# Routing rewritten around raw rows, block 1 reordered, and ScalarE's part in the combines

## The edit

- Layer 0's routing transposes the raw rows X and makes logits from them with a router matrix that holds the norm's weight (RWN); the logits are scaled by the row's inverse root mean square afterwards. The squares are summed on ScalarE, which also writes the normalised rows; the norm's weight is applied to the gathered rows in the tile pipeline. In turn 1 the combine of turn 0 and the routing are in one block and overlap by quarters, and turn 0's bn_stats over X are gone.
- The logits are made with the rows as the stationary operand, straight into the layout of tokens on partitions; before they were made with experts on partitions and transposed.
- The two choices are found by maxima over 8 experts instead of 8 x 8 comparisons; running sums over tiles are made by 15 more small matmuls instead of steps on VectorE; the one-hot matrices are compared in 16-bit with tables held in SBUF, the tile dimension innermost.
- A scatter waits for the one two before it; rows of unused places go to two spare rows instead of one.
- In the two combines ahead of a layer norm (layer 0's turn 1 and layer 1) ScalarE multiplies the first choice by its weight, VectorE adds the rest, and ScalarE applies the norm.
- Attention block 1 gets new orders on all engines; K and V are projected one turn later, two products of the context one turn earlier; the mask matmuls of the first two maxima passes write 256 columns instead of 512, and a mask copy on VectorE ahead of the block is gone.

```diff
@@ -240,7 +240,10 @@
     R, name = g.banks, ("U", b, n)
     R.wait_free(pe, name, half)
     for r in (2 * half, 2 * half + 1):
-        if n < KC:
+        if n < KC and not g.padded:
+            pe.matmul(R.strip(name, r).rearrange("p (e k) -> p e k", e=2)[:, :, P:S], g.IDENTB[:], g.HIDB[:].unsqueeze(1).broadcast_to([P, 2, P]),
+                      start=True, stop=False, skip_group_check=True)
+        elif n < KC:
...
-            last = pe.matmul(R.bank(("lg", b))[0:E, :], g.RW[:, c, :], g.ZNT[:, c, BT * P * b:BT * P * (b + 1)], start=(c == 0), stop=(c == KC - 1))
...
+        w = g.RWN if layer == 0 else g.RW
+        for t in range(BT * b, BT * (b + 1)):
+            for c in range(KC):
+                last = pe.matmul(R.bank(("lt",))[:, E * t:E * (t + 1)], g.ZNT[:, c, P * t:P * (t + 1)], w[:, c, :], start=(c == 0), stop=(c == KC - 1))
+        if b == BLOCKS - 1:
+            R.filled(last, ("lt",))
...
+    def copy_transposed(eng, b, c):
+        R.wait_full(eng, ("zT", b, c))
+        dst, src = g.ZNT[:, c, BT * P * b:BT * P * (b + 1)], R.bank(("zT", b, c))
+        R.drained(eng.activation(dst, src, ACT.Copy) if layer or turn or c == 0 else eng.tensor_copy(dst, src), ("zT", b, c))
+
+    def top_two(dve, step):
+
+        order_of = order.unsqueeze(1).broadcast_to(each)
+        step(dve.scalar_tensor_tensor(g.RANK[:], g.LOGIT[:], 0.0, order_of, ALU.is_equal, ALU.mult))
+        step(dve.tensor_reduce(g.TOP[:], g.RANK[:], AX.X, ALU.max))
+        step(dve.tensor_tensor(g.CHOSEN[:, 0, :, :], g.RANK[:], spread(g.TOP[:]), ALU.is_equal))
+        step(dve.scalar_tensor_tensor(g.LEFT[:], g.CHOSEN[:, 0, :, :], -BIG, g.LOGIT[:], ALU.mult, ALU.add))
+        step(dve.tensor_reduce(g.TOP[:], g.LEFT[:], AX.X, ALU.max))
+        step(dve.tensor_tensor(g.RANK[:], g.LEFT[:], spread(g.TOP[:]), ALU.is_equal))
+        step(dve.tensor_tensor(g.RANK[:], g.RANK[:], order_of, ALU.mult))
+        step(dve.tensor_reduce(g.TOP[:], g.RANK[:], AX.X, ALU.max))
+        step(dve.tensor_tensor(g.CHOSEN[:, 1, :, :], g.RANK[:], spread(g.TOP[:]), ALU.is_equal))
+        dve.tensor_tensor(g.BOTH[:], g.CHOSEN[:, 0, :, :], g.CHOSEN[:, 1, :, :], ALU.add).then_inc(g.chosen_ready, 1)
+
+    def chosen_sums(dve, step):
+
+        dve.wait_ge(g.scores_exp, k)
+        step(dve.tensor_reduce(g.TMAX[:], g.SCORE[:], AX.X, ALU.add))
+        step(dve.tensor_tensor(g.PAIRS[:], g.SCORE[:].unsqueeze(1).broadcast_to(pairs), g.CHOSEN[:], ALU.mult))
+        step(dve.tensor_reduce(g.SUMS[:], g.PAIRS[:], AX.X, ALU.add))
...
-        src = g.TOTAL
-        for n, by in enumerate((1, 2, 4, 8)):
-            dst = g.RUN[n % 2]
-            step(dve.tensor_copy(dst[:, 0:by, :], src[:, 0:by, :]))
-            yield
-            step(dve.tensor_tensor(dst[:, by:NT, :], src[:, by:NT, :], src[:, 0:NT - by, :], ALU.add))
-            yield
-            src = dst
...
+        step(dve.tensor_tensor(g.UPTO[:], upto, g.TILE[:].unsqueeze(1).broadcast_to([P, E, E]), ALU.mult))
-        step(dve.tensor_tensor(g.PLACE[:], g.PLACE[:], g.TOTAL[:], ALU.subtract))
+        step(dve.tensor_reduce(g.CUM[:], g.UPTO[:], AX.X, ALU.add))
...
+        dve.wait_ge(g.tables_ready, layer + 1)
         for n in range(2):
-            wide = [P, NT, TILES]
-            step(dve.tensor_tensor(g.OJ[:, n, :, :], tile_number.unsqueeze(1).broadcast_to(wide), g.PJ[:, n, :].unsqueeze(2).broadcast_to(wide), ALU.is_equal))
+            wide = [P, TILES, NT]
+            step(dve.tensor_tensor(g.OJ[:, n, :, :], g.TILEN[:], g.PJH[:, n, :].unsqueeze(1).broadcast_to(wide), ALU.is_equal))
             yield
-            step(dve.tensor_tensor(g.OJ[:, n, :, :], g.OJ[:, n, :, :], token[:, n, :].unsqueeze(2).broadcast_to(wide), ALU.mult))
+            step(dve.tensor_tensor(g.OJ[:, n, :, :], g.OJ[:, n, :, :], g.TOKEN[:].unsqueeze(1).broadcast_to(wide), ALU.mult))
             yield
-            wide = [P, NT, P]
-            dve.tensor_tensor(g.OS[:, n, :, :], row_number.unsqueeze(1).broadcast_to(wide), g.PS[:, n, :].unsqueeze(2).broadcast_to(wide), ALU.is_equal).then_inc(g.onehot_ready, 1)
+            wide = [P, P, NT]
+            dve.tensor_tensor(g.OS[:, n, :, :], g.ROWN[:], g.PSH[:, n, :].unsqueeze(1).broadcast_to(wide), ALU.is_equal).then_inc(g.onehot_ready, 1)
...
-        for n in range(2):
-            last = pe.matmul(R.bank(("count",))[:, NT * E * n:NT * E * (n + 1)], g.TRIB[:, n, :], both, start=True, stop=True)
+        bank = R.bank(("count",))
+        pe.matmul(bank[:, NT * E:2 * NT * E], g.TRIB[:, 1, :], both, start=True, stop=True)
+        pe.matmul(bank[:, 0:NT * E], g.TRIB[:, 0, :], both, start=True, stop=True)
+        for by in range(1, NT):
+            last = pe.matmul(bank[:, E * by:NT * E], g.TRIB[:, 1, :], both[:, 0:E * (NT - by)], start=False, stop=True, skip_group_check=True)
...
+            if turn:
+                token_loads(sp, g, 0)
...
+                for b in range(BLOCKS):
+                    tiles = slice(BT * b, BT * (b + 1))
+                    pool.wait_ge(g.squares_ready, (k - 1) * BLOCKS + b + 1)
+                    pool.tensor_tensor(g.TRSTD[:, tiles], g.SQ[:, tiles], g.TPOW[:, tiles], ALU.pow).then_inc(g.rms_ready, 1)
+            if first_load:
+                pool.wait_ge(g.router_loaded, (4 if layer == 0 else 8) * 16)
+                pool.tensor_copy(g.TOKEN[:], token)
+                pool.tensor_copy(g.TILEN[:], tile_number.unsqueeze(2).broadcast_to([P, TILES, NT]))
+                pool.tensor_copy(g.ROWN[:], row_number.unsqueeze(2).broadcast_to([P, P, NT])).then_inc(g.tables_ready, 1)
+            if layer == 0 and turn == 0:
+
+                pool.tensor_copy(g.X0[:], X[:]).then_inc(g.residual_ready, 1)
+            elif layer == 0:
+                for b in range(BLOCKS):
+                    tiles = slice(BT * b, BT * (b + 1))
+
+                    pool.wait_ge(g.zn_ready, (k - 1) * BLOCKS + b + 1)
+                    pool.tensor_tensor(X[:, tiles, :], X[:, tiles, :], g.X0[:, tiles, :], ALU.add).then_inc(g.residual_ready, 1)
...
+                if turn:
+                    act.wait_ge(g.g_used, b + 1)
+                if layer == 0:
+                    for t in range(BT * b, BT * (b + 1)):
+                        last = act.activation(g.ZN[:, t, :], X[:, t, :], ACT.Square, scale=D ** -0.5, accum_out=g.SQ[:, t:t + 1])
+                    last.then_inc(g.squares_summed, 1)
                 for c in range(KC):
-                    R.wait_full(act, ("zT", b, c))
-                    R.drained(act.activation(g.ZNT[:, c, BT * P * b:BT * P * (b + 1)], R.bank(("zT", b, c)), ACT.Copy), ("zT", b, c))
-                if b:
-                    copy_logits(act, b - 1)
-            copy_logits(act, BLOCKS - 1)
+                    if layer or turn or c == 0:
+                        copy_transposed(act, b, c)
+            if layer == 0:
+                for b in range(BLOCKS):
+                    act.wait_ge(g.rms_ready, (k - 1) * BLOCKS + b + 1)
+                    for t in range(BT * b, BT * (b + 1)):
+                        last = act.activation(g.ZN[:, t, :], X[:, t, :], ACT.Copy, scale=g.TRSTD[:, t:t + 1])
+                    last.then_inc(g.zn_ready, 1)
...
-                    for t in range(NT):
-                        step(dve.bn_stats(g.TST[:, t, :], X[:, t, :]))
-                        step(dve.bn_aggr(g.TMV[:, t, :], g.TST[:, t, :]))
...
+                dve.tensor_tensor(g.RWN[:], g.RW[:], g.NORMW[:].unsqueeze(2).broadcast_to([P, KC, E]), ALU.mult).then_inc(g.rwn_ready, 1)
+                for b in range(BLOCKS):
+                    copy_transposed(dve, b, 1)
+                    mean_squares(b)
+            elif layer == 0:
+                for b in range(BLOCKS):
+                    token_sums(dve, g, step, 0, b)
+                    if b:
+                        mean_squares(b - 1)
+                mean_squares(BLOCKS - 1)
...
-            step(dve.tensor_tensor(g.GT[:], other, own, ALU.is_gt))
-            step(dve.tensor_tensor(g.EQ[:], other, own, ALU.is_equal))
-            step(dve.tensor_tensor(g.EQ[:], g.EQ[:], before.unsqueeze(1).broadcast_to([P, NT, E, E]), ALU.mult))
-            step(dve.tensor_tensor(g.GT[:], g.GT[:], g.EQ[:], ALU.add))
-            step(dve.tensor_reduce(g.LOGIT[:], g.GT[:], AX.X, ALU.add))
...
-                        last = pe.transpose(R.bank(("zT", b, c))[:, P * t:P * (t + 1)], src[:, BT * b + t, P * c:P * (c + 1)], g.IDENT[:])
+                        last = pe.transpose(R.bank(("zT", b, c))[:, P * t:P * (t + 1)], X[:, BT * b + t, P * c:P * (c + 1)], g.IDENT[:])
...
-                    last = pe.matmul(R.bank(("index", n))[:, 0:TILES], g.OS[:, n, t, :], g.OJ[:, n, t, :], start=(t == 0), stop=(t == NT - 1))
+                    last = pe.matmul(R.bank(("index", n))[:, 0:TILES], g.OS[:, n, :, t], g.OJ[:, n, :, t], start=(t == 0), stop=(t == NT - 1))
...
+def token_sums(dve, g, step, r, q):
+    X, own = g.X, range(QT * q, QT * (q + 1))
```

(145 more changed lines are left out.)

422 lines of the change are left out of this document (163 added, 259 removed).

## The computation

```python
for _ in range(2):                       # layer 0's mixture
    z_norm = z * rsqrt(mean(z * z) + 1e-6) * norm_w
    scores = softmax(z_norm @ router_w)
    topk_vals, topk_idx = top_k(scores, 2)
    topk_vals = topk_vals / (sum(topk_vals) + 1e-9)
    z = z + sum_over_chosen(topk_vals * swiglu(z_norm, w1[e], w3[e], w2[e]))
x = layernorm(x + z)
...                                      # layer 1: causal attention, linear attention on the context
scores = softmax(xt @ gate_w.T + gate_b)             # layer 1's mixture, once
y = sum_over_chosen(scores[e] * expert_e(xt))
z = silu(xt @ ws1.T + bs1) * (xt @ ws3.T + bs3) @ ws2.T + bs2    # shared expert, every token
x = layernorm(x + y + z)
```

## The kernel as it stood

| what | us |
|---|---|
| time, median of 3 (lowest to highest) | 1586.24 (1585.68 to 1586.36) |
| the profiled execution, its time | 1587.85 |
| the profiled execution, its span | 1586.0 |
| TensorE / VectorE / ScalarE / GpSimd busy | 1249.6 / 858.8 / 496.3 / 475.8 |
| layer 0, turn 0: normalising of rows done; first gather issued | 375.4; 417.6 |
| layer 0, turn 0: result loads issued; combine starts; combine ends | 646.6; 652.0; 673.0 |
| layer 0, turn 1: first gather issued | 725.2 |
| stretch of attention block 1 in which TensorE works | 991 to 1262 |
| layer 1: first gather on the chain; combine starts on VectorE | 1403.3; 1554.0 |

### One profiled run, no edit

How to read it: one execution, slowest core, us unless ns; L and a number is a source line. 1 busy time by engine, 2 the same in 40 slices (tenths; PEclk the granted TensorE clock), 3 DMA queues, 4 the chain that set the end, 5 groups by cost and what they waited for, 6 DMA issues and landing times. The chain is left out here.

```text
span 1586.0 us, 27705 instructions
## 1 busy us (share of the span) xinstructions
PE 1249.6 (79%) x10128; PEld 976.6 (62%) x10129; DVE 858.8 (54%) x1825; ACT 496.3 (31%) x873; POOL 475.8 (30%) x536
## 2 busy tenths in 40 slices
PE   4688989863399999135999990799999979989960
PEld 4445555531399999114999990567777735568750
DVE  5678988756633333554333326356777844434426
ACT  1447776521122222021222220334433321114420
POOL 2344555311233332022333321021321200036641
PEclk9979999986699999666999995899999989989985
DMA  6000000009011111313111103000000051012214
GB/s 208 15 2 1 2 2 2 2 22 358 24 48 48 50 46 34 116 53 99 50 48 48 46 30 113 14 8 8 8 8 15 1 195 64 1 40 76 79 60 162
DMA packets 47108, 87.44 MB, mean 55 GB/s; under 512 B 7257, under 2 KB 30706, under 8 KB 45746
## 3 DMA queue, kind: packets, MB, share of 16 engines
q1 hardware_dynamic: 33746, 50.99, 9.3%
q0 software_dynamic: 11408, 31.74, 6.4%
q10 hardware_dynamic: 1872, 3.57, 0.6%
HBM read 62.56 MB, written 23.72 MB: 54 GB/s over the span
## 5 line engine op out<-in xcount | busy, mean ns | idle before, releaser
L1914 PE MATMUL psum<-ROWS_T,PLACE_G 128*128 128x128 f32 x3120 | 373.5, 278 | 0.0
L1914 PEld LDWEIGHTS psum<-ROWS_T,PLACE_G 128*128 128x128 f32 x3120 | 363.7, 194 | 0.7
L1724 POOL DMA_INDIRECT results<-YS,SIDX x117 | 118.3, 1011 | 311.7 <-ACT YS L1796 268.1
L1834 DVE TENSOR_TENSOR HH<-psum,SLT 128x512 f32<-128x512 f32 x78 | 54.0, 692 | 266.0 <-PE psum L1914 266.0
L1717 POOL DMA_INDIRECT XS<-rows,IDX x117 | 122.5, 1047 | 248.4 <-POOLq L1474 200.9
L1926 PE MATMUL psum<-WB,HH 128*128 x780 | 187.5, 380 | 0.1
L1926 PEld LDWEIGHTS psum<-WB,HH 128*128 128x128 f32 x780 | 139.4, 191 | 14.6 <-issue 0.5
L1824 DVE COPY PLACE_G<-WA 128x2048 f32 (+1 forms) x117 | 123.3, 1056 | 30.8 <-issue 29.4
L434 DVE TENSOR_REDUCE MX<-psum 128x4 f32<-128x1024 f32 (+1 forms) x96 | 112.6, 1218 | 47.1 <-PE psum L258 39.8
L1796 ACT ACTIVATE YS<-psum 128x256 f32<-128x256 f32 x117 | 44.9, 384 | 263.9 <-PE psum L1926 262.7
L1774 ACT ACTIVATE ROWS_T<-psum 128x256 f32<-128x256 f32 x117 | 44.6, 381 | 117.8 <-PE psum L1901 117.3
(11 more groups left out here) (349 smaller groups left out, 2211.3 us busy)
## 6 DMA issues: line engine op xcount, KB each, us to landing
PLACE_G<-results SPq DMA_DIRECT2D x24, 512.0 KB, 4.9
WA<-in_wa SPq DMA_DIRECT2D x8, 1024.0 KB, 10.5
CT<-in_ctxT SPq DMA_DIRECT2D x16, 256.0 KB, 2.7
WB<-in_wb SPq DMA_DIRECT2D x8, 512.0 KB, 11.6
rows<-SHARED SPq DMA_DIRECT2D x8, 512.0 KB, 2.8
WA<-in_wa SPq DMA_DIRECT2D x8, 512.0 KB, 7.0
X<-in_x SPq DMA_DIRECT2D x8, 256.0 KB, 12.1
WB<-in_wb SPq DMA_DIRECT2D x8, 256.0 KB, 7.3
```

The lines of the kernel that those rows point to most:

```text
L1724: pool.indirect_dma_start(g.y_dram, bass.IndirectOffsetOnAxis(ap=g.SIDX[:, j:j + 1], axis=0), g.YS[:, j % XSLOTS, :], None).then_inc(g.y_s ...
L1834: dve.tensor_tensor(g.HH[:, c % 2, :, :].rearrange("p f t -> p (f t)"), H3[c % 2][:, 0:FH], g.SLT[:, c % 2, :, :].rearrange("p f t -> p (f ...
L1914: last = pe.matmul(bank[:, P * f:P * (f + 1)], g.WCUR[:, c % 2, n, FH * half + P * f:FH * half + P * (f + 1)], g.ROWS_T[:, c % 2, n, :], s ...
```

## Measured

Run time went down by 4.6%.

The kernel after the change takes 1512.47 us (median of 4 runs, 1510.33 to 1514.48) against 1586.02 us for the kernel before in the same runs: ratio 0.9536, 95% interval 0.9520 to 0.9553. The forecast of 1492 us had the direction right, but it claimed 94 us where 73.6 were had, and the time lies just over the range's end of 1512. The profiled execution's span is 1508.3 us, 77.7 less than before.

The account below looks back on a forecast made before the run. The prediction took a serial chain with TensorE idle to bound layer 0's routings; 31 + 33 + 6 + 4 + 8 + 4 + 8 = 94 us of gains led to 1492 us, range 1468 to 1512.

Parts of the forecast that it names:

- a serial chain with TensorE idle: Layer 0's routings: a serial chain sets the time; in the first window TensorE has nothing to do for 23.3 us.
- Selection and sort: Layer 0's routings: the two top choices, running sums and one-hots get shorter by about 12 us in each turn.
- Transposes and logits that now overlap the combine: Layer 0's turn 1: about 5 us of transposes and logits leave the chain from result loads to first gather.
- Turn 0 was forecast to give 31 us: Layer 0's first routing: earlier transposes and shorter selection alone move the first gather to about 383; with weights, 31 us counted.
- the weights' landing near 390 us: Layer 0's turn 0: tiles need all weights, some 15 MB at 353 GB/s, lasting from 347 to about 390.
- Turn 1 (33 us: Layer 0's second routing, result loads to first gather: statistics, root's wait, normalising, overlapped transposes and logits, shorter selection; 33 us.
- the tail before it: Ends of layer 0's tile stages: with two scatters in flight, two tails give 4 us together.
- Layer 1's routing (4 us gain forecast): Layer 1's routing loses the separate logits transposes, 4 us, because TensorE's shared-expert work bounds that stretch.
- Layer 1's tiles (6 us forecast): Layer 1's expert tiles: two scatters in flight end the 2.43 us wait for the last to land; 6 us.
- GpSimd's own work becomes the limit: Layer 1's tiles: with two scatters in flight GpSimd's own work sets the time, a gain of 6 us.
- The two combines (8 us): The two combines: ScalarE's part in them gives 8 us.
- Attention block 1 (8 us forecast): Attention block 1, TensorE busy 254.4 of 271 us: halved mask columns and a shorter ramp give perhaps 8 us.

## Review

### Why the prediction was right about the direction and wrong about the size

By the spans of the two profiled executions the measured 73.6 us lie in four places. Layer 0's two routings take 25.1 and 20.2 us less, layer 1's expert tiles 20.7 us less, and attention block 1 11.5 us less. The main cause is the routings: before, TensorE waited behind statistics and normalising (23.3 us in turn 0), and now the transposes of raw rows start at once or beside the combine. The second is that a scatter no longer waits for the one just before it to land; with that wait put back alone the kernel took 0.9662 of the time before instead of 0.9536, 20.0 us more. Only this second cause has a run of its own. That of the routings and of block 1 is read from the traces; no run put the statistics or block 1's old orders back.

The prediction went wrong mostly because the three routings brought 37.1 us together (25.1 + 20.2 - 8.2) where it had counted 70 (31, 33 + 2, and 4). Only the tiles, far better than forecast, brought the total near, and that was luck.

- **That layer 0's routings are a serial chain with TensorE idle, and that raw rows let it start at once, was right.** TensorE stood idle for the first 23.3 us before. After the change it starts with the block, the statistics are gone, normalising runs on ScalarE beside the logits, and the large 16-bit one-hot takes 1.22 us instead of 2.29. The Trainium skill's page "VectorE: DVE Perf Modes", section "Mode 2×_1P — pack two bf16 into one 32-bit read", describes a mode in which two 16-bit values are read at once; the near halving agrees. Selection and sort, forecast at 12 us less, took 19.8 instead of 30.8 us in turn 0.

- **"Transposes and logits that now overlap the combine" (5 us) was the step that failed first.** The forecast took their time on TensorE to be as before or shorter, and so left 6.9 us from the end of turn 1's combine to the selection (21.4 before, less 3.1, 6.4 and 5). It took 10.1, because the granted clock stayed at 0.50 throughout, where the kernel before had reached 1.00 within its routing. TensorE was busy 13.73 of 13.80 us ahead of that selection. The new logits hold 128 rows stationary and stream 8 columns; at 0.50 one block of 512 rows takes 3.42 us, where the old form took 1.88 us once the clock had risen. The transposes of a block took 1.97 instead of 1.09 us for the same reason. The form itself is no dearer: in an execution without GpSimd's residual adds, in which the clock stood at 1.00 for a moment in turn 0, 512 rows of new logits took 1.92 us. But with them the clock stayed low, and with the old form of logits put back alone it rose again in all three routings. Then the selection came 6.8 us after the combine, 3.5 us sooner in turn 0 and 3.2 us sooner in turn 1, and the kernel took 0.9480 of the time before instead of 0.9536, 8.9 us less.

- **Turn 0 was forecast to give 31 us, bound by the weights' landing near 390 us.** (From 417.6 to 390 is 27.6 us; the forecast's 31 does not follow from its own 390.) The first gather came at 391.10 us, 1.2 us after VectorE's last index, so the chain held it: from the router load 21.4 us of transposes and logits on TensorE and 19.8 us of selection and sort. The routing alone had been forecast to reach 383, by 23.3 and 12 us. Of these 35.3 us, 3.9 were never to be had, since the idle window began at 347.4 us, still within the attention block, and the router load came at 351.3. TensorE's part took 21.4 us instead of 16.0, which cost 5.3, and selection and sort gave 11.0 instead of 12. That leaves the 25.1 measured. The time of the weights was nearly right: the last load landed at 392.7 us (issued at 376.66, 16.0 us to landing), 1.4 us before the first gathered rows reached TensorE. A shorter chain would soon meet them.

- **Turn 1 (33 us, and 2 at the tail before it) brought 20.2, which is 14.8 less.** The tail was right: with the wait for the last scatter put back the result loads came 12.75 us after the last result copy instead of 10.55. But the combine had moved behind a block's end, which costs 6.7 us from GpSimd's last act. With the last landing waited for by SyncE instead of GpSimd, the loads came 8.30 us after the last result copy. Before, that exit ran beside the combine. The combine itself ended 5.5 us sooner after its start, where 7.2 us of statistics had been counted, since VectorE waited 1.8 us for result loads. The low clock put the selection 3.2 us later. And GpSimd's residual adds, which before ran while VectorE waited for logits, now fell on the selection: without them the stretch from the first combine step to the first gather took 45.1 instead of 48.7 us. These costs do not simply add up. Without the adds and with the old logits that stretch took 44.5 us, 4.2 us less and not 6.8, for VectorE then waited 2.3 us for the exponentials. So the runs show 6.7 and 4.2 of the 14.8 us; how the rest divides was not tried.

- **On the adds, the Trainium skill could have warned.** Its page "SBUF — State Buffer", section "SBUF: two separate sides", says that VectorE and GpSimd share a pair of ports as an exclusive lock, which a VectorE operation with two inputs in SBUF needs against a GpSimd operation that reads SBUF. The traces agree: the operations of 2.04 and 2.31 us have two such inputs, while the reduction just ahead of them took 0.29 us under the same adds.

- **Layer 1's routing (4 us gain forecast) lost 8.2 us.** The mechanism, that TensorE's own work bounds this stretch, was right, and so was that the transposes back disappear; but at the low clock the new form took TensorE longer than the old one with them. The shared expert began 20.7 instead of 17.3 us into the block, and its first products ran at a clock of 0.75 for 9.4 us. With the old form of the logits this stage took 119.4 us instead of 126.9 (118.7 before). Of the rest, the index sums with one-hots read at a stride of 16 elements took 2.73 instead of 0.98 us, between the last output product and the indices.

- **Layer 1's tiles (6 us forecast) gave 20.7: the mechanism was right, the size off.** The mis-sized step was "GpSimd's own work becomes the limit". I had taken the chain's pieces (gather 1.18, issue 0.77, scatter 0.99, issue 0.30, together 3.24 us) as work that cannot overlap. With two scatters in flight the stage ran for 92 us at TensorE's 2.87 us a tile, so the 0.77 us ahead of a scatter was not all GpSimd's own. With only the wait for the last scatter put back, the stage took 145.1 us again instead of 124.5.

- **The two combines (8 us) gave 2.6, and the tail ahead of the first (2 us) 2.2.** VectorE's period for a quarter fell from 6.6 to 5.2 us, but ScalarE's first product (1.70 us) is now ahead of the first VectorE step, and the last quarter's root, product and norm (1.0, 0.2 and 2.1 us) follow one another at the end.

- **Attention block 1 (8 us forecast) gave 11.5.** TensorE's busy time in the block fell from 266.5 to 257.3 us, 6.9 of it in the mask products with half the columns (17.5 to 10.6 us for 64 records). How much of the remaining 2.3 us of idle time is due to which order was not tried.

### What to carry to other kernels

When work moves onto an idle engine, cost it in its new shape and at both levels of the clock, for the change can keep the clock low: here 512 rows of logits took 1.92 us at one level and 3.42 us at the other. When stages are made to overlap, list what ran in the old gaps (adds on GpSimd, an engine's exit from a block), because it now falls on the chain. For a chain of asynchronous transfers, read the issue gaps as possibly part of the wait: one more transfer in flight may bring the pitch down to that of the next engine, here 2.87 us a tile.

### What was not expected of the hardware

- TensorE was busy for 20.6 of 21.3 us in turn 0 (349.9 to 371.2 us) and the granted clock stayed at 0.50. With the same transposes and the old logits it rose to 0.93 in 358 to 361 us. With products of 512 columns ahead of turn 1's routing it stood at 1.00 in 631 to 634 us, and at 0.56 in the next 3 us, with transposes. Nor is it the same each time: in one of the executions with the new logits it stood at 1.00 for some 2 us of turn 0 (354.2 to 356.1 us), without any product of 512 columns there, and was back at 0.50 by 357.0.
- A block in which GpSimd has issued indirect DMAs is left 6.7 us after GpSimd's last act (988.40 to 995.09 us before, 935.75 to 942.44 us after, 618.49 to 625.16 us in the run in which it left early); the two attention blocks, where it issued none, are left after 1.0 us (348.82 to 349.87, 1219.42 to 1220.46 us). What GpSimd does in that time no row shows.
